# A feed-forward, attention, feed-forward layer on eight cores: value matmuls moved in front of the scores, loads moved earlier, last piece halved

**Profile.** How to read it: one execution, slowest core, us unless ns; L and a number is a source line. 1 busy time by engine, 2 the same in 40 slices (tenths; PEclk the granted TensorE clock), 3 DMA queues, 4 the chain that set the end, 5 groups by cost and what they waited for, 6 DMA issues and landing times.

```text
span 3010.0 us, 65642 instructions; the slowest of 8 cores (2996.3 to 3010.0 us)
## 1 busy us (share of the span) xinstructions
PE 2946.4 (98%) x24778; PEld 1649.2 (55%) x24778; DVE 1059.6 (35%) x1862; ACT 1405.9 (47%) x1558; POOL 318.0 (11%) x560
## 2 busy tenths in 40 slices
PE   7999999899999999999999999999999999999999
PEld 4445866444465474564654446547456465444588
DVE  5333212454433424424345543342442444222111
ACT  2111001222777777777732277777777772111100
POOL 2100200100011010110110001101011011000011
PEclk9999999999999999999999999999999999999999
DMA  7976757776364364473668636535446357111142
GB/s 230 281 209 179 198 183 218 211 201 194 110 178 168 131 171 155 133 222 110 184 195 222 196 108 178 169 131 171 154 134 222 108 169 196 43 43 43 60 141 88
DMA packets 237840, 484.54 MB, mean 161 GB/s; under 512 B 104992, under 2 KB 154144, under 8 KB 227616
## 3 DMA queue, kind: packets, MB, share of 16 engines
q1 hardware_dynamic: 217120, 404.83, 45.5%
q0 software_dynamic: 20416, 75.51, 7.7%
HBM read 386.94 MB, written 83.89 MB: 156 GB/s over the span
## 4 chain that ended last, share of the span: by engine, by line
PE 89%; DMA 4%; DVE 2%; issue 2%; ACT 2%; SPq 1%; POOL 0%; DVEq 0%; ACTq 0%; POOLq 0%
PE psS L562 20%; PE psF L562 20%; PE psF L595 11%; PE psV L595 10%; PE psV L1263 9%; PE psS L1246 9%; PE psS L992 6%; PE psS L1008 2%; PE psV L1008 2%; ACT eb L1284 1%; DMA wgs<-wgT 1%; DMA wint<-L_ffn_w_up 1%; DVE hsb L653 1%; DVE thb L645 0%; SPq L469 0%
## 5 line engine op out<-in xcount | busy, mean ns | idle before, releaser
L1284 ACT ACTIVATE eb<-psS,cb 128x1024 bf16<-128x1024 f32 x1024 | 1084.4, 1111 | 350.9 <-PE psS L1246 350.9
L1263 PEld LDWEIGHTS psV<-Vs,eb 128*128 128x128 bf16 x8192 | 341.6, 97 | 268.2 <-issue 187.8
L622 ACT ACTIVATE thb<-psS 128x512 f32<-128x512 f32 (+1 forms) x198 | 115.7, 584 | 663.2 <-PE psS L562 659.0
L562 PE MATMUL psF<-xall,wgs 128*128 128x512 bf16 x1536 | 412.7, 380 | 7.5 <-DMA wgs<-wgT 7.0
L562 PE MATMUL psF<-xall,wus 128*128 128x512 bf16 x1536 | 411.8, 379 | 6.2 <-DVE hsb L653 5.7
L1263 PE MATMUL psV<-Vs,eb 128*128 128x65 bf16 x8192 | 409.7, 193 | 0.0
L595 PE MATMUL psF<-wds,hsb 128*128 128x256 bf16 x3072 | 393.1, 273 | 0.0
L562 PE MATMUL psS<-xall,wgs 128*128 128x512 bf16 (+1 forms) x1584 | 366.4, 374 | 5.0 <-ACT xall L489 2.7
L562 PE MATMUL psS<-xall,wus 128*128 128x512 bf16 (+1 forms) x1584 | 364.8, 373 | 3.8 <-DVE hsb L653 3.8
L595 PE MATMUL psV<-wds,hsb 128*128 128x256 bf16 x3072 | 337.5, 273 | 5.4 <-DMA wds<-wdT 5.4
L595 PEld LDWEIGHTS psV<-wds,hsb 128*128 128x128 bf16 x3072 | 301.0, 98 | 42.0 <-issue 5.9
(11 more groups left out here) (82 smaller groups left out, 1728.8 us busy)
## 6 DMA issues: line engine op xcount, KB each, us to landing
wgs<-wgT SPq DMA_DIRECT2D x120, 512.0 KB, 3.8
wus<-wuT SPq DMA_DIRECT2D x120, 512.0 KB, 5.0
wds<-wdT SPq DMA_DIRECT2D x40, 1536.0 KB, 7.9
xb<-L_attn_x SPq DMA_DIRECT2D x32, 512.0 KB, 6.6
rb<-L_attn_x SPq DMA_DIRECT2D x64, 256.0 KB, 5.9
x1s<-rb POOLq DMA_DIRECT2D x64, 256.0 KB, 5.2
xb<-x1s SPq DMA_DIRECT2D x32, 512.0 KB, 6.3
wgs<-w SPq DMA_DIRECT2D x32, 512.0 KB, 7.0
```

The source lines that it names most:

```text
L562: inst = e.matmul(out[:, 0:n], w[:, o:o + 128], xall[:, xo:xo + n], start=(dc == 0), stop=(dc == 7))
L622: e.activation(th, gate_bank(u, j)[:, 0:n], AF.Silu, scale=QS).then_inc(s_gc, 1)
L1263: inst = e.matmul(bank(psV, par)[:, qt * 65:(qt + 1) * 65], eb[:, (i % NE) * 1024 + par * 512 + qt * 128: (i % NE) * 1024 + par * 512 + (q ...
L1284: e.activation(eb[:, (i % NE) * 1024:(i % NE + 1) * 1024], psS[:, (i % 2) * 1024:(i % 2 + 1) * 1024], AF.Exp, bias=cb8[:, hp:hp + 1], scal ...
```

**Starting point.**

| what | before |
|---|---|
| median of 3 runs | 3013.99 us (3008.96 to 3015.99) |
| profiled execution's own time, its span | 3011.76 us, 3010.0 us (slowest of 8 cores, 2996.3 to 3010.0) |
| TensorE matmuls busy | 2946.4 us (98%) |
| VectorE, ScalarE, GpSimd busy | 1059.6, 1405.9, 318.0 us |
| mean granted TensorE clock of the cores | 0.996 to 0.998 |
| TensorE idle for the transposed x tiles at the start (`psF` L482) | 16.7 us, 5 times, longest 11.2 us |
| for the copies of these tiles (`psS` L562 <- `xall`) | 2.7 us, 2 times |
| for the weights of the projections (`psS` L992) | 3.8 + 2.4 us, 4 times |
| for the down weights (`psV` L595) | 5.4 us, 2 times |
| scores for the exponents two steps back (`psS` L1246) | 4.3 us, 8 times |
| four 512-column matmuls in the woven stretch, start to start of the next block | 0.87 us (1201.84 to 1202.71) |
| last residual in the output buffer, issue of its store, end of the span | 3002.75 + 0.69, 3004.01 + 0.72, 3010.0 us |

**Task.**

```python
def _silu(x): return jax.nn.silu(x)

def attn(x, ln_g, ln_b, Wq, bq, Wk, bk, Wv, bv):        # x: 2048 x 1024 per sequence, 16 heads
    xn = layernorm(x) * ln_g + ln_b
    q, k, v = xn @ Wq + bq, xn @ Wk + bk, xn @ Wv + bv
    w = softmax(q @ k.T * (1 / 8), axis="keys")          # per head of 64
    return w @ v

def ffn(x, w_gate, w_up, w_down):                        # int32 weights times 1/127, hidden 3072
    return (silu(x @ wg.T) * (x @ wu.T)) @ wd.T

x = x + 0.5 * ffn(layernorm(x))
x = x + attn(layernorm(x))
x = x + 0.5 * ffn(layernorm(x))
```

**Patch.** The lag of the values behind the scores goes from 2 steps to 4. At an even step i TensorE now computes the values of i-4 and i-3, then the scores of i and i+1, and then the feed-forward ticks of both steps; the first value block of a head is no longer put behind the ticks of its step. The outputs of a head are taken by VectorE and GpSimd ahead of the ticks of step 3 of the next head (before: step 1).

At the start, x tiles 4 to 7 get a buffer of their own and are loaded at once, and only two tiles are transposed ahead of the first piece. A projection unit's first weights are loaded one by one through the down pieces 4 to 7 of the unit before it instead of all at piece 0; its value weights are issued later, and the second slab of the next feed-forward unit is loaded together with the first. The last down piece of all is taken in two halves, in separate banks, with a residual and a store (by SyncE's queue) each.

```diff
-LAG = 2
+LAG = 4
...
-PE_TILE = {(5, 7): 4, (5, 15): 5, (7, 7): 6, (8, 7): 7,
+PE_TILE = {(0, 7): 2, (1, 7): 3, (5, 7): 4, (5, 15): 5, (8, 7): 6, (9, 7): 7,
...
+    xc = at("xc", 159744, 4 * 1024, F32)
...
+    def x_of(t):
+        return (xc if 4 <= t < 8 else xb)[:, (t % 4) * 1024:(t % 4 + 1) * 1024]
...
-                if k == 0 and 1 <= i <= 4:
+                if k == 0 and 1 <= i <= 2:
                     transpose_pe(e, i - 1)
...
+                last = nx is None and i == u.nd - 1
                 out = down_bank(u, R)[:, a * 256:(a + 1) * 256]
+                if last and a == 1:
+                    out = bank(psS, 0)[:, 0:256]
...
-                if k == 23:
+                if k == 23 or (last and k == 11):
                     inst.then_inc(s_dn, 1)
...
+        def last_residual(d):
+            R = u.R0 + d
+            sl = R % 4
+            e.wait_ge(d_r[sl], 16 * (R // 4 + 1))
+            for a in range(2):
+                r = rb[:, sl * 512 + a * 256:sl * 512 + (a + 1) * 256]
+                y = bank(psS, 0)[:, 0:256] if a else down_bank(u, R)[:, 0:256]
+                e.wait_ge(s_dn, R + 1 + a)
+                e.scalar_tensor_tensor(out=r, in0=y, in1=r, scalar=C_SILU,
+                                       op0=ALU.mult, op1=ALU.add).then_inc(s_do, 1)
...
+            if c == 1 and pv is not None and pv.kind == "Q":
+                return
...
+                    for l in range(4, 8):
+                        x_load(e, l)
                 if k == 3 and 1 <= i <= 4:
-                    x_load(e, i + 3)
+                    x_load(e, i + 7)
...
-                if nx is not None and nx.kind == "Q" and i == 0 and k == 2:
+                if nx is not None and nx.kind == "Q" and 4 <= i < 8 and k == 2:
                     if nx.s == 0:
                         e.wait_ge(d_w, 16 * 12)
                     e.wait_ge(s_u, u.j0 + u.nu)
-                    for c in range(4):
-                        projection_load(e, nx, c)
+                    projection_load(e, nx, i - 4)
...
-            if g == 0 and k == 5 and i in (4, 6, 8, 10):
-                c = i // 2 - 2
+            if g == 0 and k == 5 and i in (3, 6, 9, 12):
+                c = i // 3 - 1
...
                 slab_load(e, nx.J0)
+                slab_load(e, nx.J0 + 1)
...
                 for i in range(512):
+                    j = i - LAG
                     if i % 2 == 0:
+                        if j >= 0:
+                            values(e, s, j)
+                            values(e, s, j + 1)
                         scores(e, s, i)
                         scores(e, s, i + 1)
-                    j = i - LAG
-                    if j >= 0 and j % 16 != 0:
-                        values(e, s, j)
                     advance(st, ticks_of(i))
-                    if j >= 0 and j % 16 == 0:
-                        values(e, s, j)
```

More of the change, by code:

```diff
@@ L178, in casts_at @@
     return out
-PE_TILE = {(5, 7): 4, (5, 15): 5, (7, 7): 6, (8, 7): 7,
+PE_TILE = {(0, 7): 2, (1, 7): 3, (5, 7): 4, (5, 15): 5, (8, 7): 6, (9, 7): 7,
            (11, 7): 8, (12, 7): 9, (13, 7): 10, (13, 15): 11}
-ACT_TILE = {(5, 8): 4, (6, 0): 5, (7, 9): 6, (8, 9): 7,
+ACT_TILE = {(0, 9): 2, (1, 9): 3, (5, 8): 4, (6, 0): 5, (8, 9): 6, (9, 9): 7,
             (11, 9): 8, (12, 9): 9, (13, 9): 10, (14, 0): 11}
-DVE_STATS = {(4, 3): 4, (4, 9): 5, (5, 3): 6, (5, 9): 7,
-             (8, 3): 8, (9, 5): 9, (10, 5): 10, (11, 5): 11}
-DVE_NORM = {(4, 10): 4, (5, 4): 5, (5, 10): 6, (5, 11): 7,
+DVE_STATS = {(4, 3): 4, (4, 9): 5, (5, 4): 6, (5, 9): 7,
+             (7, 3): 8, (8, 3): 9, (9, 5): 10, (10, 5): 11}
+DVE_NORM = {(4, 10): 4, (5, 3): 5, (5, 10): 6, (6, 3): 7,
             (9, 3): 8, (10, 3): 9, (11, 3): 10, (12, 3): 11}
-SP_TILE = {(5, 4): 8, (5, 11): 9, (6, 4): 10, (7, 4): 11,
-           (20, 4): 12, (20, 5): 13, (20, 6): 14, (20, 7): 15}
+SP_TILE = {(20, 4): 12, (20, 5): 13, (20, 6): 14, (20, 7): 15}
 def before_unit(test):
@@ L322, in build_program @@
     d_x = sems("d_x", 4)
+    d_xc = sems("d_xc", 4)
     s_bn = sem("s_bn")
@@ L345, in build_program @@
     d_ro = sems("d_ro", 4)
+    d_end = sem("d_end")
     d_wi = sems("d_wi", 4)
@@ L404, in x_load @@
         row = u.row + l * 128
-        if t >= 4:
-            e.wait_ge(s_xn, t - 3)
+        if t >= 8:
+            e.wait_ge(s_xn, t - 7 if t < 12 else t - 3)
         if u.kind == "Q":
@@ L410, in x_load @@
             await_x2(e, u.s, row)
-        e.dma_start(xb[:, (t % 4) * 1024:(t % 4 + 1) * 1024],
-                    source(u)[row:row + 128, :]).then_inc(d_x[t % 4], 16)
+        e.dma_start(x_of(t),
+                    source(u)[row:row + 128, :]).then_inc((d_xc if 4 <= t < 8 else d_x)[t % 4], 16)
     def ln_stats(e, t):
-        x = xb[:, (t % 4) * 1024:(t % 4 + 1) * 1024]
+        x = x_of(t)
         bn = bnb[:, (t % 2) * 12:(t % 2 + 1) * 12]
-        e.wait_ge(d_x[t % 4], 16 * (t // 4 + 1))
+        if 4 <= t < 8:
+            e.wait_ge(d_xc[t % 4], 16)
+        else:
+            e.wait_ge(d_x[t % 4], 16 * (t // 4 + (1 if t < 4 else 0)))
         e.bn_stats(bn[:, 0:6], x[:, 0:512])
@@ L440, in ln_norm @@
         e.tensor_scalar(out=xntm[:, (t % 2) * 1024:(t % 2 + 1) * 1024],
-                        in0=xb[:, c * 1024:(c + 1) * 1024],
+                        in0=x_of(t),
                         scalar1=mvb[:, c * 2:c * 2 + 1], scalar2=rsb[:, c:c + 1],
@@ L608, in ffn_act @@
                     e.copy(warm[:], half[:, 0:1])
-                if k == 1 and 1 <= i <= 4:
+                if k == 1 and 1 <= i <= 2:
                     take_tile(e, i - 1)
@@ L733, in ffn_dve @@
                         gains(e, nx, 0, 8)
-                if k == 23 and i == u.nd - 1:
+                if k == 23 and i == u.nd - 1 and nx is not None:
                     residual(i)
+                if k == 23 and i == u.nd - 1 and nx is None:
+                    last_residual(i)
             yield
@@ L868, in ffn_sp @@
                         x_load(e, nx.t0 + i + 3)
+                if nx is None and i == u.nd - 1 and k == 23:
+                    sl = (N_R - 1) % 4
+                    for a in range(2):
+                        r0 = u.row + u.G - 256 + a * 128
+                        e.wait_ge(s_do, N_R + a)
+                        e.dma_start(out_d.ap()[u.s][r0:r0 + 128, 768:1024],
+                                    rb[:, sl * 512 + a * 256:sl * 512 + (a + 1) * 256]
+                                    ).then_inc(d_end, 16)
             yield
@@ L1427, in _ @@
             for c in range(4):
-                e.wait_ge(d_ro[c], 16 * (N_R // 4))
+                e.wait_ge(d_ro[c], 16 * (N_R // 4 - (1 if c == (N_R - 1) % 4 else 0)))
+            e.wait_ge(d_end, 32)
     es.close()
```

**Estimate beforehand.** TensorE, busy for 2946 of 3010 us, was taken to bound the kernel. The terms summed to 3014 - 16 + 15 + 22 = 3035 us; 3034 us was predicted, range 2998 to 3056 us.

**Outcome.** Slower: a run takes 1.4% more time than it did.

| | before | after |
|---|---|---|
| median of five runs | 3011.09 us | 3053.94 us |
| ratio of the times | | 1.0135 (95% interval 1.0122 to 1.0148): slower |
| profiled execution, time and span | 3011.76, 3010.0 us | 3057.19, 3055.3 us |
| mean granted TensorE clock of the cores | 0.996 to 0.998 | 0.993 to 0.997 |

The account below looks back on a forecast made before the run.

Parts of the forecast that it names:

- The hidden product comes too late for the up bank: Eighth tick of a piece: waits for the hidden product rise from one piece in ten to one in three, 15 us.
- The value block that opens a head waits for VectorE: Head's first value block: awaits the output operations 0.9 us in some half of 62 heads, less in others, about 22 us.
- The switch from values to scores: On TensorE, ahead of the scores: costs what the switch from feed-forward work to scores costs now, so no gain.
- The strongest objection: Scores start at once behind short value matmuls, saving 0.1 us at 512 switches: 51 us back, about 2985 us; faster 0.25.
- The scores' waits for exponents: Scores on TensorE: their 4.3 us of waits for exponents are now hidden behind the values.
- The moved loads: Second slab, projection weights, start and last piece: earlier loads and the split last piece save some 12 us of waits.
- The second slab: Weight-slab wait after the projections, 7.0 us in two waits: loading the second slab early takes away about 6 us.

**Why the prediction was right in its direction and the weave, and wrong about the loads.**

The change made the kernel slower by 1.35% (1.0122 to 1.0148): 3053.9 us against 3011.1. Forecast were 3034 us, in a range of 2998 to 3056, slower with a chance of 0.63; so the loss was twice the forecast one, and the time lay 2 us inside the upper end of the range. The main cause is that TensorE was given the values in front of the scores: the feed-forward ticks then follow directly behind the scores, before VectorE has freed what they, and the next head's first value block, must overwrite. With scores and values exchanged and all else as in the changed kernel, the ratio to before was 0.9997 (0.9985 to 1.0009), and the two stretches of core 0 in which attention is woven into feed-forward work fell from 1578.7 to 1535.2 us. Gaps below are distances between the starts of two matmuls that exceed the pace by over 60 ns, in these stretches on core 0.

- **The hidden product comes too late for the up bank, which TensorE overwrites from the eighth tick of a gate and up piece on: right.** Forecast were 15 us more, from a block of values that leaves the place between scores and ticks, and a share of pieces that wait growing from one in ten to one in three. The gaps went from 26 (10.2 us) to 69 (29.4 us) in 192 pieces: 19 us more. In the list of waits, from which the forecast was made, the row went from 5.7 us in 20 waits to 16.7 us in 43: 11 us more. The forecast could be counted from one timeline since everything hangs on the scores: both exponents follow them, tanh follows the exponents, and the product follows tanh.
- **The value block that opens a head waits for VectorE: right in mechanism, its size in part by luck.** Forecast were 22 us, from 0.9 us in half of 62 heads and less in others; but half of 62 heads at 0.9 us are 28 us already. Measured were 30 gaps of 0.75 us in the mean, 22.4 us, and none before: the count was right, a single wait was taken too long, and the sum was set lower than its terms. With the outputs one step earlier in VectorE's program, and TensorE's untouched, these gaps fell to 6.9 us, so it is the order of VectorE's program that makes most of this wait. (The Trainium skill, PSUM — Partial Sum Buffer, section Engine vs sequencer instructions, says that VectorE's queue is strictly first in, first out; the trace agrees: outputs whose values lay ready from 1194.86 on began at 1196.78, as the hidden product in front of them ended.)
- **The switch from values to scores costs what the one from feed-forward work to scores cost: right.** A value block of 16 with the switch to the scores behind it took 0.581 us (median). Before, a block of 16 took 0.486 us and the switch from a long matmul to the scores 0.096 us, 0.582 together. The strongest objection, that this switch would be free and give back 51 us, fell.
- **The scores' waits for exponents: nearly right.** 4.3 us were to be won; the waits fell from 4.3 to 1.2 us (in gaps, from 5.1 to 1.3). With 2.2 us less in all other gaps, 35.6 us are left of the 41.6 us of the first two points, and the woven stretches grew by 35.2 us. The joined blocks won a little too (0.486 us where two blocks of 8 take 0.250 us each, some 4 us in all), which was not forecast; delays of under 60 ns took about as much again.
- **The moved loads: this step failed.** Some 12 us of gain were forecast for the second slab, the projections' weights, the start and the last piece. On core 0 start and first units gave 6.3 us and the last unit 0.9 us, but the two first projection units lost 13.5 us (11.8 in the mean of the cores). I had taken all waits for projection weights as what earlier loads could take away, and looked only at the loads that moved forward. The value weights' issue moved back, from query pieces 4, 6, 8 and 10 to pieces 3, 6, 9 and 12, and the last of them landed behind the point where TensorE wanted it: 5.7 us of waiting in the first unit and 6.6 in the second, 12.2 us in all against 2.1 before. With their issue alone put back, 10.4 of the 11.8 us came back.
- **The second slab: nothing to win.** Forecast were 6 us for loading the second slab of the next unit's weights together with the first. In both traces SyncE issued the second slab within a microsecond of the first, at 700.04 us before and at 699.91 us after (core 0): its program had been free to run ahead. What TensorE waited for was the third slab, whose slot comes free only when the first has been used. The list of waits names the buffer, not the slab; the timeline before would have told:

```profile
720.30 0.32 SPq L741 DMA_DIRECT2D wgs<-wgT  x1
...
728.86 1.89 PE L562 MATMUL psF<-xall,wgs 128*128 128x512 bf16 x8 [1.53 <-DMA wgs<-wgT]
```

The row of this wait was 4.5 us before and 3.4 us after on core 0, but 5.5 and 5.6 us in the mean of the cores.

On core 0, which lost 38.2 us, the sum had been -16 + 15 + 22 = +21 us. Of the two waits 41.6 us came instead of 37. Of the 16 us of gains only 3.4 us came (41.6 less 38.2): the rest of the woven stretches gave 6.4 us, the shared units outside them 3.4 us, and the loads of the other units, instead of giving, took 6.3 us (13.5 less 7.2). So the loads are the term that was mis-sized, and the larger part of the loss stood in the forecast with its causes. With the old lag and the old order of scores and values alone put back, the time was 3018.5 and 3023.3 us.

In the time itself the value weights' issue is worth 9.2 us by the mean of the eight cores (3044.5 us in the changed kernel, 3035.3 with the issue put back), near the 10.4 us that the projection units gave. The median of the slowest core fell by only 5 to 6 us; the two intervals overlap, and why it fell by less stays open.

**What to carry to other kernels.**

When two programs are woven on a saturated engine, ask of every block that is moved what slack it gave: the 0.25 us of values behind the scores did no waiting themselves, they were the time in which ScalarE and VectorE finished. Moving such a block costs nothing on the engine that carries it, and it is paid at the next buffer that must be free. Second, an order on the fast engine and the order on the helper that frees its banks must be moved together; and a load is early or late by the instruction that uses it, so look at those that an edit moves back as closely as at those that it moves forward.

**What the runs showed of the hardware.**

A long wait of TensorE cost more than its length. The changed kernel's windows on core 0 (us, then the busy time of PE, PEld, DVE, ACT and POOL, the granted clock, the DMA share and GB/s):

```profile
562.00:567.00 5.00, 0.00 (x0) 0.00 (x0) 0.43 (x1) 0.69 (x1) 0.00 (x0) 0.72 0.99 331
567.00:570.80 3.80, 3.15 (x8) 1.20 (x9) 0.00 (x0) 0.00 (x0) 0.00 (x0) 0.50 1.09 286
571.00:578.00 7.00, 7.00 (x44) 3.33 (x43) 3.94 (x9) 0.00 (x0) 0.00 (x0) 1.00 0.12 49
```

After 5.66 us without a matmul the granted clock was 0.50, the lower of its two levels (1.2 GHz), and eight value matmuls took 3.48 us from start to start of the next group (567.65 to 571.13) instead of 1.83 (571.13 to 572.96): 1.65 us on top of the wait. With the value weights' issue put back the wait was 1.60 us, and the eight took 1.83 us. The kernel before has a case between them: behind a wait of 2.92 us for a slab (until 1707.67 us, core 0) the granted clock was 0.67 in the mean of the next 5.1 us, and eight gate matmuls took 2.98 us to the next group, where eight took 1.73 us ahead of the wait. The Trainium skill (TensorE: Matmul & The Clock Gate, section What's actually happening) says that the array's clock is gated down when it has been idle; the trace agrees, with the 0.50 behind 5.66 us without a matmul.

Switching between scores, which use 64 rows of the array, and matmuls of 128 rows costs 0.096 us into the scores, whether a matmul of 512 columns stands in front (0.312 us from start to start instead of 0.216) or one of 65 columns (0.125 instead of 0.029). Behind the scores, and ahead of them where a matmul of 512 columns stands in front, the timeline shows 0.42 us in which no weights were loaded: the next weights were loaded at the start of their own matmul (both at 1195.39 us on core 2 after the change), and not some 0.2 us ahead of it as elsewhere (1195.62 and 1195.84).
